# A local attention loop in three steps for each stream instead of seven

**Profile.** The page is one execution under the profiler, slowest core; times in us unless marked ns, Lnnn a source line. Parts: engine busy times, 40 slices in busy tenths (PEclk is TensorE's granted clock), DMA queues, the critical chain, the costliest instruction groups (busy, mean ns, idle before and its releaser), DMA issues. The chain is left out here.

```text
span 1342.0 us, 22270 instructions
## 1 busy us (share of the span) xinstructions
PE 1030.0 (77%) x7903; PEld 651.9 (49%) x7903; DVE 768.4 (57%) x2308; ACT 530.1 (40%) x1482; POOL 453.1 (34%) x577
## 2 busy tenths in 40 slices
PE   4886878788887778962886887788888688971994
PEld 2553555456544433351653565456653333341894
DVE  6877853784344593264776863685343595253343
ACT  1753563465211104711762564366311102720673
POOL 6115521660230102435214631452130201425584
PEclk9998898999878787975998898899888797985898
DMA  5000100300001000025000100210000100013223
GB/s 199 2 2 16 33 9 1 95 17 10 3 16 56 8 1 1 1 74 206 9 10 16 33 9 1 79 33 9 1 19 0 63 1 0 2 66 99 56 66 112
DMA packets 26704, 48.18 MB, mean 36 GB/s; under 512 B 6605, under 2 KB 18001, under 8 KB 25184
## 3 DMA queue, kind: packets, MB, share of 16 engines
q1 hardware_dynamic: 24064, 42.48, 10.2%
q0 software_dynamic: 2528, 4.24, 1.0%
HBM read 31.72 MB, written 8.51 MB: 30 GB/s over the span
## 5 line engine op out<-in xcount | busy, mean ns | idle before, releaser
L671 PE MATMUL ps<-place,hT 128*128 128x512 f32 x224 | 126.4, 692 | 27.6 <-DVE normal L1383 25.8
L1667 POOL TENSOR_SCALAR small<-mv 128x4 f32<-128x4 f32 x32 | 7.3, 229 | 335.7 <-DVE mv L1262 335.7
L1718 POOL TENSOR_TENSOR rn<-rn,mhalf 128x8 f32<-128x8 f32 x64 | 112.3, 1755 | 5.3
L1068 ACT ACTIVATE probs<-probs,nm 128x77 f32<-128x77 f32 x256 | 88.5, 347 | 60.6 <-DVE nm L1354 60.3
L662 PE MATMUL ps<-cs,probs 128*77 128x128 f32 (+1 forms) x512 | 79.1, 290 | 31.2 <-ACT probs L1096 20.2
L1550 DVE TENSOR_REDUCE region<-ps 128x2 f32<-128x768 f32 (+3 forms) x88 | 92.0, 1120 | 11.8 <-PE ps L947 11.8
L662 PEld LDWEIGHTS ps<-cs,probs 128*77 128x77 f32 (+1 forms) x512 | 64.4, 153 | 58.1 <-ACT probs L1096 25.1
L1217 ACT ACTIVATE probs<-ps 128x1024 f32<-128x1024 f32 (+3 forms) x44 | 28.4, 706 | 141.2 <-PE ps L970 141.2
L671 PEld LDWEIGHTS ps<-place,hT 128*128 128x128 f32 x224 | 43.2, 217 | 82.2 <-DVE normal L1383 47.3
L1562 DVE COPY region<-ps 64x512 f32<-64x512 f32 x32 | 22.0, 689 | 97.4 <-PE ps L983 96.9
L970 PE MATMUL ps<-region 32*128 32x128 f32 (+3 forms) x512 | 74.6, 521 | 2.8 <-DVE region L1552 2.8
(11 more groups left out here) (268 smaller groups left out, 2468.1 us busy)
## 6 DMA issues: line engine op xcount, KB each, us to landing
region<-region SPq DMA_DIRECT2D x56, 130.0 KB, 2.3
place<-weights SPq DMA_DIRECT2D x4, 1668.0 KB, 11.4
region<-down_in SPq DMA_DIRECT2D x2, 2064.0 KB, 8.6
place<-constants SPq DMA_DIRECT2D x2, 2048.0 KB, 7.8
place<-up_in SPq DMA_DIRECT2D x2, 2048.0 KB, 8.0
region<-rows SPq DMA_DIRECT2D x39, 65.0 KB, 1.9
region<-routed SPq DMA_DIRECT2D x8, 256.0 KB, 4.7
wt<-weights SPq DMA_DIRECT2D x2, 640.0 KB, 5.9
```

Of the source, the lines that this page charges most:

```text
L671: last = nc.tensor.matmul(bank[0:rows, 0:cols], lhsT, rhs, start=(i == 0), stop=(i == len(terms) - 1))
L1068: last = nc.scalar.activation(row, row, ACT.Exp, bias=st.nm[:, i % 2, n:n + 1], accum_out=st.sums_of[:, t % 2, 4 * g + n:4 * g + n + 1])
L1718: g.tensor_tensor(rn, rn, mhalf[:, 0:8], ALU.pow).then_inc(st.norms.sem, 1)
```

**Old kernel.**

| | before |
|---|---|
| time, median of 3 | 1342.45 us (1341.6 to 1344.34) |
| the profiled execution | 1343.7 us, span 1342.0 us |
| granted clock of TensorE, mean | 0.876 |
| TensorE busy | 1030.0 us (77%) |
| VectorE busy | 768.4 us (57%) |
| ScalarE busy | 530.1 us (40%) |
| GpSimd busy | 453.1 us (34%) |

**Computes.**

```
for l in range(2):                            # rows (2, 1024, 128): 4 pieces of 512 in the kernel
    q, k, v = split(shift_token(x) @ wqkv)    # 8 heads of 64
    q, k = l2norm(q) * qs, l2norm(k) * ks
    q, k = rotary_xpos(q, k)
    attn = softmax(mask(q_window @ k_window_and_the_one_before))   # windows of 64
    x = x + (attn @ v) @ wo
    x = x + gated_ffn(layernorm(shift_token(x)))
```

**Change tried.** The seven yields of an iteration become three: "B scores", "B turns" and "B outputs". On TensorE the scores of tile i-2 and the output transposes of i-3 come ahead of the first projection, and the four transposes of the rotated tile and of the weights stand in one step. On ScalarE the exponentials of both halves of the heads follow each other. On VectorE the maxima come ahead of the product with the norms, and the output division stands between the second rotation and its addition. On GpSimd both norms stand in one step. All operations and their shapes stay.

```diff
@@ -763,9 +763,6 @@
                             settle(S, T, M)
                             for i in range(TILES + 3):
                                 r, u, o = i - 1, i - 2, i - 3
-                                if i < TILES:
-                                    product(st, ("B qk", l, i, 0), [(tile(hT, i), wqkv[:, 0:512])], ring=st.Q)
-                                yield ("B first", l, i)
                                 if 0 <= u < TILES:
                                     banks = []
                                     for e in range(2):
@@ -788,24 +785,29 @@
                                 if 0 <= o < TILES:
                                     pe.wait_ge(*st.R.emptied(("B o", l, o, 1)))
                                     turn(st, ("B oT", l, o), lambda n: st.o8[:, n * P:(n + 1) * P], ring=st.U)
-                                yield ("B s", l, i)
-                                for j, name in enumerate(("B tq", "B tk")):
-                                    if 0 <= r < TILES:
-                                        pe.wait_ge(*st.rotated.done((l, r)))
-                                        turn(st, (name, l, r), lambda n: st.t1[r % 2][:, n // 2, (2 * j + n % 2) * P:(2 * j + n % 2 + 1) * P], ring=st.U)
-                                    if j and i < TILES:
-                                        product(st, ("B qk", l, i, 1), [(tile(hT, i), wqkv[:, 512:1024])], ring=st.Q)
-                                    yield (name, l, i)
+                                if i < TILES:
+                                    product(st, ("B qk", l, i, 0), [(tile(hT, i), wqkv[:, 0:512])], ring=st.Q)
+                                yield ("B scores", l, i)
+
+                                def turn_rotated(j, name):
+                                    turn(st, (name, l, r), lambda n: st.t1[r % 2][:, n // 2, (2 * j + n % 2) * P:(2 * j + n % 2 + 1) * P], ring=st.U)
+
+                                if 0 <= r < TILES:
+                                    pe.wait_ge(*st.rotated.done((l, r)))
+                                    turn_rotated(0, "B tq")
+                                if i < TILES:
+                                    product(st, ("B qk", l, i, 1), [(tile(hT, i), wqkv[:, 512:1024])], ring=st.Q)
                                 if 0 <= u < TILES:
                                     for e in range(2):
                                         pe.wait_ge(*st.R.emptied(("B s", l, u, e)))
                                         turn(st, ("B p", l, u, e), lambda n: st.probs[:, e, n * P:(n + 1) * P], ring=st.R)
-                                yield ("B p", l, i)
+                                if 0 <= r < TILES:
+                                    turn_rotated(1, "B tk")
+                                yield ("B turns", l, i)
                                 if 0 <= u < TILES:
                                     pe.wait_ge(*st.U.emptied(("B v", l, u)))
                                     for t in range(max(u - 1, 0), u + 1):
                                         pe.wait_ge(st.values_shifted[t], 16 * (l + 1) * (2 if t + 1 < TILES else 1))
-                                if 0 <= u < TILES:
                                     for e in range(2):
                                         reuse(st.R)
                                         bank = st.R.take(("B o", l, u, e))
@@ -818,10 +820,9 @@
                                                     st.probsT[:, e, n * P + win * WIN:n * P + (win + 1) * WIN],
                                                     v[:, u, h * (LHD + 1):h * (LHD + 1) + VN], start=True, stop=True)
                                         last.then_inc(st.R.fill(("B o", l, u, e)), 1)
-                                yield ("B o", l, i)
                                 if i < TILES:
                                     product(st, ("B v", l, i), [(tile(hT, i), wqkv[:, 1024:1536])], ring=st.U)
-                                yield ("B v", l, i)
+                                yield ("B outputs", l, i)
                             settle(st.Q, st.U, st.R)
                             wo_l = w(f"bwo{l}").rearrange("p (c d) -> p c d", c=PAIRS)
                             tokens(st, ("B wo", l), lambda t: [(st.oT[:, n, t * P:(t + 1) * P], wo_l[:, n, :]) for n in range(PAIRS)])
@@ -1097,44 +1098,42 @@
                                                                     ACT.Exp, bias=st.nm[:, e, n:n + 1])
                                     last.then_inc(st.R.empty(key), 1)
 
-                                if i < TILES:
-                                    squares(0)
-                                yield ("B first", l, i)
-                                if 0 <= o < TILES:
-                                    key = ("B oT", l, o)
-                                    act.wait_ge(*st.U.filled(key))
-                                    nc.scalar.activation(st.oT[:, :, o * P:(o + 1) * P], st.U.bank(key).rearrange("p (n k) -> p n k", n=PAIRS),
-                                                         ACT.Copy).then_inc(st.U.empty(key), 1)
-                                yield ("B s", l, i)
-                                if 0 <= u < TILES:
-                                    exponentials(0)
-                                act.wait_ge(*st.cleared.done("B"))
-                                for name, dst, at in (("B tq", st.qT, 0), ("B tk", st.kT, WIN)):
+                                def turned_qk(name, dst, at):
                                     if 0 <= r < TILES:
                                         key = (name, l, r)
                                         act.wait_ge(*st.U.filled(key))
                                         nc.scalar.activation(dst[:, :, at + r * P:at + (r + 1) * P],
                                                              st.U.bank(key).rearrange("p (n k) -> p n k", n=PAIRS), ACT.Copy
                                                              ).then_inc(st.U.empty(key), 1)
-                                    if name == "B tk":
-                                        if i < TILES:
-                                            squares(1)
-                                        if 0 <= u < TILES:
-                                            exponentials(1)
-                                    yield (name, l, i)
+
+                                act.wait_ge(*st.cleared.done("B"))
+                                if 0 <= o < TILES:
+                                    key = ("B oT", l, o)
+                                    act.wait_ge(*st.U.filled(key))
+                                    nc.scalar.activation(st.oT[:, :, o * P:(o + 1) * P], st.U.bank(key).rearrange("p (n k) -> p n k", n=PAIRS),
+                                                         ACT.Copy).then_inc(st.U.empty(key), 1)
+                                if i < TILES:
+                                    squares(0)
+                                if 0 <= u < TILES:
+                                    exponentials(0)
+                                    exponentials(1)
+                                turned_qk("B tq", st.qT, 0)
+                                yield ("B scores", l, i)
+                                if i < TILES:
+                                    squares(1)
                                 if 0 <= u < TILES:
                                     for e in range(2):
                                         key = ("B p", l, u, e)
                                         act.wait_ge(*st.R.filled(key))
                                         nc.scalar.activation(st.probsT[:, e, :], st.R.bank(key), ACT.Copy).then_inc(st.R.empty(key), 1)
-                                yield ("B p", l, i)
-                                yield ("B o", l, i)
+                                turned_qk("B tk", st.kT, WIN)
+                                yield ("B turns", l, i)
                                 if i < TILES:
                                     key = ("B v", l, i)
                                     act.wait_ge(*st.U.filled(key))
                                     nc.scalar.activation(st.vnat_heads[:, i, :, 0:LHD], st.U.bank(key).rearrange("p (h d) -> p h d", h=LHEADS),
                                                          ACT.Copy).then_inc(st.U.empty(key), 1)
-                                yield ("B v", l, i)
+                                yield ("B outputs", l, i)
                             yield ("B wo", l)
                             yield ("B y2", l)
                             shift(("B y2", l))
@@ -1386,7 +1385,13 @@
 
                             for i in range(TILES + 3):
                                 r, u = i - 1, i - 2
-                                yield ("B first", l, i)
+                                if 0 <= u < TILES:
+                                    for e in range(2):
+                                        key = ("B s", l, u, e)
+                                        if u:
```

(26 more changed lines are left out.)

**Forecast.** VectorE was taken to pace while projections run, a TensorE-ScalarE chain to bound i = 4 and 5. Gains of 4 us less 1 gave 3 us a loop, 12 in all: 1342.5 - 12 = 1331 us, range 1318 to 1347.

**Effect.** The edit saved 2.4% of the run time.

The changed kernel takes 1311.45 us (median of 4, 1310.7 to 1313.42) against 1343.39 us (median of 4, 1341.6 to 1348.32) before: ratio 0.9759, 95% interval 0.973 to 0.9787. That is 32 us less. The profiled execution took 1313.42 us with a span of 1311.6 us, at a mean granted clock of TensorE of 0.886 (before 0.876).

What follows compares the result with a forecast made beforehand.

Steps and rivals of the forecast that it cites:

- Step 1: In i = 2 and 3 VectorE paces and idles until stream 0's outputs are there: half a microsecond lost in each.
- Step 2: Behind the last projections, scores first on TensorE and maxima ahead of the norms' product start the exponentials about 2 us earlier.
- Step 3: In i = 4 and 5, a stream's exponentials in a row ready its weights earlier, saving about 1 us in each.
- The way to 1350 us: In i = 2 and 3 VectorE and TensorE wait for each other, 3 us each, 8 in all; slower by over 0.2%: 0.18.

**Why the prediction missed.**

I forecast 1331 us, 12 us less; measured were 1311.45 us, 32 us less. The direction was right and the size was not: 3 us for each of the four runs of the loop was forecast, 7.6 us came. A loop has seven iterations, i = 0 to 6. New tiles are projected in i = 0 to 3; in i = 4 and 5 what is left is scores, exponentials, the transposes of their results (the attention weights) and outputs.

**The main cause.** An iteration is cut into steps, and every engine does a step of stream 0, then the same step of stream 1. Most of the gain, 4.8 of 7.6 us a loop or 19 us in all, lies in i = 4 and 5, and it comes from ScalarE's order. Before, ScalarE copied the outputs of both streams in a step of their own ahead of both streams' exponentials, so stream 0's exponentials waited for stream 1's copy, and that copy waited for TensorE: they started 4.80 us after TensorE began the iteration's scores. With a stream's copy and all its exponentials in one step they started after 2.80 us. With this step of ScalarE alone cut in two again, they started after 4.86 us and the kernel took 1328.7 us (ratio to the kernel before 0.9846 instead of 0.9759): 17 of the 32 us were gone, and all of that in i = 4 and 5, which took 13.75 and 15.28 us instead of 12.23 and 12.52. That is 4.3 of the 4.8 us a loop; 1.1 us of the 4.8 came through a higher granted clock.

The rest of the new steps is needed, though it is no gain by itself. With the exponentials of a stream in a row in the old seven steps the kernel took 1355.3 us, and with them apart in the new three steps 1363.9 us; the kernel before took 1345 us beside these runs. Cutting TensorE's middle step in two, with the order of all other engines as in the changed kernel, took 1346.3 us. That is as slow as before, but for another reason: i = 5 kept its 12.53 us, and i = 0 to 3 took 67.2 us instead of 60.8 (63.6 before), because the transposes of stream 0's weights now stood behind stream 1's work, 7.25 us behind the end of their exponentials instead of 1.30.

The Trainium skill, "Trainium Architecture — The Big Picture", section "Inside one NeuronCore", says that each engine has an instruction stream of its own, and that they meet only in semaphores. The trace agrees: with TensorE's order alone changed, its time against the kernel before went from 0.9759 to 1.0003.

**Step 1, VectorE paces while the projections run, and the change loses 1 us there.** This is the step that failed. That VectorE idles until stream 0's outputs are there, ahead of their division by the sums of the weights, was right (1.39 us in i = 2 and 3.02 us in i = 3 of the second loop after), the loss was not: up to TensorE's first scores of i = 4 the loop became 2.8 us shorter, where 1 us longer was forecast. Two things make this up. From VectorE's first sum of squares to the end of its last operation of i = 3 it was 60.41 us before and 59.93 us after, as means, so the new idle time was made up for: in the second loop VectorE's wait for GpSimd's norms ahead of i = 2 (0.64 us) went, and its wait for the scores in i = 3 fell from 2.97 to 0.34 us. And TensorE began i = 4 at 1.42 us before VectorE's end instead of 0.91 us after it, 2.33 us for which the sum had no term. In place of both streams' value projections (1.98 us) only one (1.13 us) stands ahead of those scores, and VectorE's second addition stands behind its division. The same 1.4 us of lead is there in all six other kernels with three steps that were run, the slowest (1373.3 us) included; no run undid these two placements alone, so the 2.33 us are read from the traces and not shown by an experiment.

**Step 2, the exponentials start about 2 us earlier behind the last projections.** They did, by 2.00 us in i = 4 (4.80 to 2.80 us after the scores began). The reason was wrong. I gave the scores ahead of the projection on TensorE, and on VectorE the maxima of the scores, which the exponentials need, ahead of the product of the rotated queries and keys with their norms. With the projection ahead of the scores again the exponentials still started after 2.81 us, and with the maxima behind the product after 3.19 us; those kernels took 1316.0 and 1317.6 us, with intervals overlapping that of the change. It was stream 1's output copy on ScalarE that had stood ahead, as told above.

**Step 3, about 1 us less in i = 4 and 1 us in i = 5 on top.** At the same granted clock of 1.00, i = 4 went from 14.51 to 12.23 us, 0.3 us more than the 2.00 of step 2, and i = 5 from 13.97 to 12.52 us, 1.45 us. So the order won 3.7 us in these two iterations, where steps 2 and 3 forecast 4 together: the size was near, with two of the reasons missing, the output copy in both iterations and, in i = 4, the key transposes of both streams ahead of either stream's weights. I had also taken TensorE's wait of 1.43 us in i = 5 before as a wait for the last exponentials. They ended at 328.69, after TensorE went on at 327.80; it had waited for stream 0's second half, the third of four groups.

**What was left out: the clock.** Over all four loops, i = 4 and 5 together became 4.8 us shorter and not 3.7. In i = 5 before, three of the loops (from:to, length, busy times, then the granted clock, DMA share and GB/s):

```profile
190.98:206.35 15.37, 11.97 (x166) 9.53 (x165) 5.62 (x15) 7.97 (x23) 0.00 (x0) 0.89 0.01 2
...
801.16:815.13 13.97, 10.58 (x167) 8.11 (x165) 5.62 (x15) 7.86 (x23) 0.00 (x0) 1.00 0.01 2
...
929.60:946.14 16.54, 13.14 (x166) 10.71 (x165) 5.68 (x15) 8.08 (x23) 0.00 (x0) 0.79 0.00 1
```

The same work takes 13.97 us at 1.00, 15.37 at 0.89 and 16.54 at 0.79. After, i = 4 and 5 had 1.00 in all four loops. That is 1.1 us a loop on top. The clock counted elsewhere too, and both ways. In i = 2 the clock was 0.84 to 0.92 before and 1.00 after; in i = 3 it was 1.00 before and 0.91 or 0.92 in two of the four loops after, which cost 1.6 us in each; in i = 0, 1 it was 0.82 to 0.93 before and 0.70 to 0.92 after. I took the row of one loop in which i = 4 and 5 stood at 1.00 for all four.

The Trainium skill, "TensorE: Matmul & The Clock Gate", Part 1, gives two states of this clock that one will see, 1.2 and 2.4 GHz; the durations agree, with a pair of 128x512 matmuls at 1.12 or 2.08 us, so that 0.89 reads as a mixture over a stretch. What makes the level fall in one loop and not in another was not settled: i = 3 after has one order, and had 1.00 in two loops and 0.91 or 0.92 in the other two.

The sum per loop, against the 3 us forecast: 1.5 (VectorE's stretch in step 1) + 2.3 (TensorE's start of i = 4 in step 1) - 0.3 (steps 2 and 3, order) + 1.1 (clock in i = 4 and 5) = 4.6 us more, 7.6 us in all. That steps 2 and 3 came near is partly luck, as two of their reasons were wrong. The way to 1350 us that I had named, TensorE and VectorE waiting for each other in i = 2 and 3, is what happened when TensorE's step was cut, and not in the change.

**What to carry to other kernels.**

Where engines go in order through several streams, look at each instruction and ask what stands ahead of it that waits for another stream: a yield (the place where an engine turns to the other stream) is a promise that the other stream's step is ready. Judge a regrouping as a whole, since here either half cost time without the other: the new orders in the old steps 10 to 15 us, the new steps without the orders 19 to 29 us. When undoing a part brings the old time back, compare the parts of the loop before calling it the cause: the kernel with TensorE's step cut took the old time and had lost it elsewhere. In a stretch where two engines hand over in a chain, write down the times at which a stream's input was ready and at which the consumer began; the difference (here 4.05 and 7.25 us in slow orders, 1.30 us in the changed kernel) shows where an order may win, at most by that much, and busy shares don't show it.

**What the runs showed of the hardware.**

An order and the granted clock often moved together. Iteration i = 4 of the kernel with TensorE's step cut took 12.56 us at a granted clock of 1.00 and 14.23 us at 0.88, and 64 output products of 128x96 took 2.86 us at 1.00 and 5.18 us at 0.53. In kernels with longer waits (seven steps with the three orders, three steps with the exponentials apart) i = 5 had 0.80 to 0.89 where the change had 1.00, so that there a wait was paid for twice. It is no rule: i = 4 of the kernel with ScalarE's step cut took 1.5 us longer than after the change and had 1.00 in all four loops.
